# Linear jobs of a transformer layer in two 64-row lanes of TensorE

## The edit

The feature tiles hold the first half of the tokens in partitions 0 to 63 and the second half in 64 to 127, with three groups of 64 features behind one another; the weights stand in both lanes. A job with 192 features is issued for both halves at once, three products in each lane, into two banks. The transposes that make the feature tiles become products with the identity. The input tile shares its memory with another one and is loaded later, and the jobs stand at other slots.

```diff
-        xT = sb("xT", [DM, MT, S])
-        featT = sb("featT", [DM, MT, S])
+        xT = sb("xT", [2 * LANE, DC, HALF])
+        featT = sb("featT", [2 * LANE, DC, HALF])
...
-        c_tok = sb("c_tok", [P, T, D])
+        x_in = c_tok = sb("c_tok", [P, T, D])
...
+DC = D // LANE
...
-CTX_TURNED_AT, MID_TURNED_AT = 3, 12
-PROJ_AT = {4: 0, 5: 1, 6: 2}
-HIDDEN_AT = {13 + 2 * i: i for i in range(2 * FM)}
+CTX_TURNED_AT, MID_TURNED_AT = 4, 14
+PROJ_AT = {6: 0, 8: 1}
+PROJ_TILES = ((0, 1), (2,))
+HIDDEN_AT = {18: 0, 22: 1, 26: 2, 28: 3, 32: 4, 34: 5}
...
-MLP_OUT_AT = {40 + 4 * i: i for i in range(T)}
-
-X_TURNED_AT, C_TURNED_AT = 8, 57
-QUERY_AT = {9: 0, 10: 1, 11: 2, 14: 3}
-KEY_AT = {16: 0, 18: 1, 20: 2, 22: 3}
-CV_AT = {GELU_AT: range(T)}
+MLP_OUT_AT = {40: 0, 44: 1, 46: 2, 50: 3, 52: 4, 58: 5}
+
+X_TURNED_AT, C_TURNED_AT = 10, 56
+QUERY_AT = {12: 0, 16: 1}
+KEY_AT = {20: 0, 24: 1}
+CV_AT = {GELU_AT: range(T // 2)}
...
             def turn_features(ring, src):
 
+                for c in range(DC):
+                    bank = take(ring)
+                    for t in range(3):
+                        for half in range(2):
+                            last = mm(job_ps[half * LANE:(half + 1) * LANE, bank, t * P:(t + 1) * P],
+                                      src[:, half * 3 + t, c * LANE:(c + 1) * LANE], ident[0:P, 0:P])
+                    last.then_inc(bank_full, 1)
...
+            def both_lanes(ring, product, parts=1):
+
+                banks = [take(ring), take(ring)]
+                for i in range(parts):
+                    for c in range(DC):
+                        for half in range(2):
+                            last = product(i, c, half, slice(half * LANE, (half + 1) * LANE), banks[half])
+                            if i == parts - 1 and c == DC - 1:
+                                last.then_inc(bank_full, 1)
...
-            def mlp_in(ring, i):
-                m, half = divmod(i, 2)
-                bank = take(ring)
-                for k in range(MT):
-                    last = mm(job_ps[:, bank, 0:HALF], wi[:, k, m * 128:(m + 1) * 128],
-                              featT[:, k, half * HALF:(half + 1) * HALF], k == 0, k == 1)
-                last.then_inc(bank_full, 1)
...
+            def mlp_in(ring, m):
+
+                both_lanes(ring, lambda i, c, half, lane, bank: mm(
+                    job_ps[:, bank, 0:HALF], wi[lane, c, m * 128:(m + 1) * 128], featT[lane, c, :], c == 0, c == DC - 1))
```

More of the change, by code:

```diff
@@ L323 @@
 STEP_SPANS = 2 * SPANS
-PRO_JOBS = 4 + T + 4 + 4 + 4
+PRO_JOBS = 3 + T + 4 + 4 + 4
+DC = D // LANE
 MAX_FROM = 53
@@ L331 @@
 MAX_TURNED_AT = {6: 0, 30: 1, 54: 2}
-CTX_TURNED_AT, MID_TURNED_AT = 3, 12
-PROJ_AT = {4: 0, 5: 1, 6: 2}
-HIDDEN_AT = {13 + 2 * i: i for i in range(2 * FM)}
+CTX_TURNED_AT, MID_TURNED_AT = 4, 14
+PROJ_AT = {6: 0, 8: 1}
+PROJ_TILES = ((0, 1), (2,))
+HIDDEN_AT = {18: 0, 22: 1, 26: 2, 28: 3, 32: 4, 34: 5}
 GELU_AT = KINDS_SLOTS + 1
-MLP_OUT_AT = {40 + 4 * i: i for i in range(T)}
-X_TURNED_AT, C_TURNED_AT = 8, 57
-QUERY_AT = {9: 0, 10: 1, 11: 2, 14: 3}
-KEY_AT = {16: 0, 18: 1, 20: 2, 22: 3}
-CV_AT = {GELU_AT: range(T)}
-Q_SPLIT_AT, K_SPLIT_AT, C_SPLIT_AT = 15, 24, 58
-SQUARES_AT = 44
-MOMENTS1_AT, NORM1_AT, MOMENTS2_AT, NORM2_AT = 7, 10, 61, 63
+MLP_OUT_AT = {40: 0, 44: 1, 46: 2, 50: 3, 52: 4, 58: 5}
[3 more added lines that the diff above has]
+CV_AT = {GELU_AT: range(T // 2)}
+Q_SPLIT_AT, K_SPLIT_AT, C_SPLIT_AT = 17, 25, 58
+SQUARES_AT = 43
+MOMENTS1_AT, NORM1_AT, MOMENTS2_AT, NORM2_AT = 9, 11, 60, 64
 V_PLACED_AT = {2: 2, 50: 0, 62: 1}
@@ L368, in jobs_at @@
     if n:
-        jobs += 4 * (at in (CTX_TURNED_AT, MID_TURNED_AT)) + (at in PROJ_AT) + (at in HIDDEN_AT) + (at in MLP_OUT_AT)
+        jobs += DC * (at in (CTX_TURNED_AT, MID_TURNED_AT)) + (at in MLP_OUT_AT)
+        jobs += 2 * (at in PROJ_AT) + 2 * (at in HIDDEN_AT)
     if n + 1 < STEPS:
-        jobs += 4 * (at in (X_TURNED_AT, C_TURNED_AT)) + (at in QUERY_AT) + (at in KEY_AT) + len(CV_AT.get(at, ()))
+        jobs += DC * (at == X_TURNED_AT) + 4 * (at == C_TURNED_AT)
+        jobs += 2 * (at in QUERY_AT) + 2 * (at in KEY_AT) + 2 * len(CV_AT.get(at, ()))
     return jobs
@@ L378 @@
                                          initial=FIRST_JOBS))[1:]
-N_PROJ, N_MLP, N_NORM = 8, 10, 2
+N_PROJ, N_MLP, N_NORM = 2 * 4 + 4, 2 * 4 + 6, 2
 N_STACK = 2 * 2 * len(Q_PARTS)
@@ L398, in layers @@
         prob = sb("prob", [P, 3, GH, HALF])
-        x_in = sb("x_in", [P, T, D])
         resid = sb("resid", [P, T, D])
         x1 = sb("x1", [P, T, D])
-        xT = sb("xT", [DM, MT, S])
-        featT = sb("featT", [DM, MT, S])
+        xT = sb("xT", [2 * LANE, DC, HALF])
+        featT = sb("featT", [2 * LANE, DC, HALF])
         ctxt = sb("ctx", [P, T, D])
@@ L412, in layers @@
         part = [sb(f"part{i}", [DM, MT, S], F32R) for i in range(PARTS)]
-        wq, wk, wo = (sb(n, [DM, MT, D]) for n in ("wq", "wk", "wo"))
-        wcv = sb("wcv", [DM, MT, 2 * D])
-        wi = sb("wi", [DM, MT, F])
+        wq, wk, wo = (sb(n, [2 * LANE, DC, D]) for n in ("wq", "wk", "wo"))
+        wcv = sb("wcv", [2 * LANE, DC, 2 * D])
+        wi = sb("wi", [2 * LANE, DC, F])
         wo2 = sb("wo2", [128, FM, D])
         bcv = sb("bcv", [P, 2 * D])
-        bq_col, bk_col, g1_col, b1_col = (sb(n, [DM, MT]) for n in ("bq_col", "bk_col", "g1_col", "b1_col"))
+        bq_col, bk_col = (sb(n, [DM, MT]) for n in ("bq_col", "bk_col"))
+        g1_col, b1_col = (sb(n, [2 * LANE, DC]) for n in ("g1_col", "b1_col"))
         bi_col = sb("bi_col", [128, FM])
@@ L496, in load_projection @@
                 for dst, src in (
[L497 to L500, removed]
+                        *((tile[lane:lane + LANE], w[name][y].rearrange("(k p) n -> p k n", p=LANE))
+                          for tile, name in ((wq, "Wq"), (wk, "Wk"), (wcv[:, :, 0:D], "Wc"), (wcv[:, :, D:2 * D], "Wv"))
+                          for lane in (0, LANE)),
                         (bcv[:, 0:D], w["bc"][y].partition_broadcast(P)),
@@ L515, in load_mlp @@
                         (bo[:], w["bo"][y].partition_broadcast(P)),
-                        (wo[:], w["Wo"][y].rearrange("(k p) n -> p k n", p=DM)),
-                        (wi[:], w["Wi"][y].rearrange("(k p) n -> p k n", p=DM)),
+                        *((tile[lane:lane + LANE], w[name][y].rearrange("(k p) n -> p k n", p=LANE))
+                          for tile, name in ((wo, "Wo"), (wi, "Wi")) for lane in (0, LANE)),
                         (wo2[:], w["Wo2"][y].rearrange("(k p) n -> p k n", p=128)),
@@ L520, in load_mlp @@
                           for tile, name in ((g1, "g1"), (b1, "b1"), (bo2, "bo2"))),
-                        (g1_col[:], w["g1"][y].rearrange("(k p) -> p k", p=DM)),
-                        (b1_col[:], w["b1"][y].rearrange("(k p) -> p k", p=DM)),
+                        *((tile[lane:lane + LANE], w[name][y].rearrange("(k p) -> p k", p=LANE))
+                          for tile, name in ((g1_col, "g1"), (b1_col, "b1")) for lane in (0, LANE)),
                         (bi_col[:], w["bi"][y].rearrange("(k p) -> p k", p=128))):
@@ L594, in _ @@
                 load_max(n, 1)
-                if n + 2 < STEPS:
+                if (n + 2) % B == 0 and n + 2 < STEPS:
                     sp.wait_ge(bank_free, jobs_through(n, max(CV_AT)) + BANK_CREDIT)
[L597 to L601, removed]
+                    load_projection(layer_of(n + 2))
                 if n + 1 < STEPS:
@@ L615, in _ @@
                         load_c(g)
+                if n + 2 < STEPS:
+                    sp.wait_ge(bank_free, jobs_through(n, C_TURNED_AT) + BANK_CREDIT)
+                    if n + 2 >= B:
+                        sp.wait_ge(x_stored, 16 * (n + 2 - B + 1))
+                    load_input(n + 2)
                 sp.wait_ge(bank_free, jobs_through(n, max(MLP_OUT_AT)) + BANK_CREDIT)
@@ L639, in turn_features, with turn_operand @@
             def turn_features(ring, src):
+                for c in range(DC):
[5 more added lines that the diff above has]
+                    last.then_inc(bank_full, 1)
+            def turn_operand(ring, src):
                 for m in range(MT):
@@ L651, in settled, with project_t @@
                 pe.wait_ge(bank_free, ring.before + ring.count + BANK_CREDIT)
-            def project_cv(ring, t):
-                bank = take(ring)
-                for k in range(MT):
-                    last = mm(job_ps[0:P, bank, 0:2 * D], xT[:, k, t * P:(t + 1) * P], wcv[:, k, :], k == 0, k == 1)
-                last.then_inc(bank_full, 1)
-            def project_t(ring, weights, i):
-                m, half = divmod(i, 2)
[L663 to L667, removed]
+            def both_lanes(ring, product, parts=1):
[6 more added lines that the diff above has]
+                                last.then_inc(bank_full, 1)
+            def project_cv(ring, t):
+                both_lanes(ring, lambda i, c, half, lane, bank: mm(
```

(74 more changed lines are left out.)

## The computation

```python
h = tok_ref(x, w, b)                       # keep the 717 best of 1024 tokens, 8 batches
x = layernorm(h)
for i in range(4):                         # layers
    q, k, v, c = (heads(x @ W[i] + b[i]) for W, b in (q, k, v, c))   # 192 -> 12 heads x 16
    p1 = softmax(1 - cosine(c, c) + eye)
    p2 = softmax(q @ k.T / 4)
    ctx = (0.5 * p1 + 0.5 * p2) @ v
    a = layer_norm(ctx @ Wo[i] + bo[i] + x, g1[i], b1[i])
    x = layer_norm(gelu(a @ Wi[i] + bi[i]) @ Wo2[i] + bo2[i] + a, g2[i], b2[i])   # 192 -> 768 -> 192
h = h + x
h = h + experts(layernorm(h))
```

## Where the time went without the edit

| what | value |
| --- | --- |
| time, median of 3 runs | 6826.29 us (6822.12 to 6925.46) |
| profiled execution, its own time | 6865.85 us |
| its span in the trace | 6864.1 us |
| TensorE busy | 6116.5 us (89%) |
| VectorE busy | 4604.3 us (67%) |
| ScalarE busy | 3536.8 us (52%) |
| GpSimd busy | 1527.9 us (22%) |
| mean granted TensorE clock | 0.947 of full speed |

### One profiled run, no edit

The page is one execution under the profiler, slowest core; times in us unless marked ns, Lnnn a source line. Parts: engine busy times, 40 slices in busy tenths (PEclk is TensorE's granted clock), DMA queues, the critical chain, the costliest instruction groups (busy, mean ns, idle before and its releaser), DMA issues. The chain is left out here.

```text
span 6864.1 us, 111808 instructions
## 1 busy us (share of the span) xinstructions
PE 6116.5 (89%) x43101; PEld 3279.9 (48%) x43101; DVE 4604.3 (67%) x10951; ACT 3536.8 (52%) x4744; POOL 1527.9 (22%) x647
## 2 busy tenths in 40 slices
PE   0489999999989999999989999999989999998698
PEld 0245454444445554444444445444444545544456
DVE  7667666667767666666666677666766766776344
ACT  0156555555555555555555565555555665556210
POOL 3222222122222222212222222212222222221100
PEclk9899999999999999999999999999999999999777
DMA  3533222333333322333333322233333331232111
GB/s 116 115 66 69 54 50 59 63 66 74 63 74 69 69 49 46 68 67 66 63 74 69 69 53 54 55 67 66 69 74 63 69 65 45 56 62 47 28 39 32
DMA packets 205104, 432.48 MB, mean 63 GB/s; under 512 B 54077, under 2 KB 74757, under 8 KB 204469
## 3 DMA queue, kind: packets, MB, share of 16 engines
q1 hardware_dynamic: 201525, 419.29, 29.3%
q0 software_dynamic: 3072, 6.30, 0.3%
HBM read 284.18 MB, written 139.02 MB: 62 GB/s over the span
## 5 line engine op out<-in xcount | busy, mean ns | idle before, releaser
L871 ACT ACTIVATE la_prob<-la_score 120x720 f32<-120x720 f32 x4608 | 3288.1, 770 | 2665.8 <-PE la_score L631 2657.8
L993 DVE TENSOR_REDUCE la_neg_max<-la_job 120x1 f32<-120x360 f32 (+1 forms) x4608 | 2208.2, 523 | 773.9 <-PE la_job L631 765.8
L631 PE MATMUL la_out<-la_prob,la_v_aug 120*32 120x360 f32 (+1 forms) x18432 | 1702.4, 488 | 0.6 <-ACT la_prob L871 0.6
L631 PE MATMUL la_job<-la_k_stack,la_q_stack 48*120 48x360 f32 x4608 | 946.8, 346 | 82.9 <-DVE la_neg_max L993 52.6
L631 PE MATMUL la_score<-la_q_stack,la_k_stack 50*120 50x360 f32 x4608 | 937.4, 391 | 87.0 <-ACT la_prob L871 64.5
L631 PE MATMUL la_score<-la_c_stack,la_d_stack 48*120 48x360 f32 x4608 | 953.9, 393 | 42.0 <-ACT la_prob L871 36.6
L631 PEld LDWEIGHTS la_out<-la_prob,la_v_aug 120*32 120x32 f32 (+1 forms) x18432 | 491.5, 111 | 684.3 <-issue 576.6
L631 PEld LDWEIGHTS la_score<-la_c_stack,la_d_stack 48*120 48x120 f32 x4608 | 454.0, 185 | 694.2 <-ACT la_prob L871 429.9
L631 PEld LDWEIGHTS la_score<-la_q_stack,la_k_stack 50*120 50x120 f32 x4608 | 435.6, 180 | 642.0 <-ACT la_prob L871 545.4
L1190 POOL TENSOR_TENSOR la_part<-la_opT,la_part 96x1440 fp32r<-96x1440 f32 x96 | 313.2, 3263 | 1578.6 <-DVE la_part L923 1578.6
L631 PEld LDWEIGHTS la_job<-la_k_stack,la_q_stack 48*120 48x120 f32 x4608 | 535.0, 186 | 189.9 <-DVE la_neg_max L993 103.8
(11 more groups left out here) (167 smaller groups left out, 5463.6 us busy)
## 6 DMA issues: line engine op xcount, KB each, us to landing
parts_scratch<-la_part SPq DMA_DIRECT2D x192, 540.0 KB, 5.3
la_q_stack<-parts_scratch SPq DMA_DIRECT2D x576, 90.0 KB, 3.2
la_k_stack<-parts_scratch SPq DMA_DIRECT2D x576, 90.0 KB, 4.0
la_c_stack<-parts_scratch SPq DMA_DIRECT2D x576, 90.0 KB, 4.9
la_d_stack<-parts_scratch SPq DMA_DIRECT2D x576, 90.0 KB, 5.8
la_x_in<-state_scratch SPq DMA_DIRECT2D x32, 540.0 KB, 4.5
la_resid<-state_scratch SPq DMA_DIRECT2D x32, 540.0 KB, 9.4
state_scratch<-la_x SPq DMA_DIRECT2D x32, 540.0 KB, 10.4
```

Source lines behind the costliest of these rows:

```text
L631: return nc.tensor.matmul(out, a, b, start=start, stop=stop)
L871: nc.scalar.activation(prob[:, at % 3, 2 * pair:2 * pair + 2, :], score_ps[0:P, 2 * pair:2 * pair + 2, 0:HALF], ACT.Exp, scale=-1.0 if at ...
L993: nc.vector.tensor_reduce(neg_max[:, g, half, at:at + 1], keys, AX.XY, ALU.max, negate=True).then_inc(bank_free, 1)
```

## Measured

Run time went up by 2.4%.

The changed kernel takes 7008.12 us (median of 4 runs, 6992.91 to 7011.68) against 6848.63 us for the kernel before, measured beside it: 1.0242 times as long, 95% interval 1.0188 to 1.0296. The ratio and its interval leave out the one execution of the kernel before (6925.46 us) that lay over 1.5% above its fastest. Forecast were 6585 us.

A forecast was written before the change was run, and what follows sets the result against it. TensorE, busy 89% of the span, was taken to bound the 32 layer steps; 345 + 70 - 150 - 64 = about 200 us saved, taken as 240 us, for 6585 us, 8 in 10 between 6430 and 6740.

The forecast's parts named there:

- The two 64-row lanes overlap: In the five product groups, 1378.5 us busy, 3 of 4 product times remain: about 345 us less.
- the transposes of features: On TensorE, the transposes that make the feature tiles: nothing was counted for them.
- A paired job waits 0.4 us for its second bank: Ahead of 12 pairs a step outside the context and value projection, TensorE stands still some 0.4 us: about 150 us lost.
- Jobs moved away from their producers: On TensorE, most waits on copied features and some ahead of the output projection go: about 70 us less.
- The projection of context and values neither wins nor loses: There three pairs follow one another and wait for banks, so its quarter, 64 us, is not won.
- Bank waits may partly hide behind ScalarE: On TensorE, part of the bank waits may be hidden, so 240 us was taken instead of about 200 us.
- lanes that do not overlap: Float32 products: six run where four did, 690 us more, about 7450 us; slower by over 2% was given 0.11.

## Review

### Why the prediction was wrong

The forecast was 6585 us, 240 us faster; the kernel became 160 us slower (7008 against 6849 us). The main cause is that a job for both lanes claims two of the three PSUM banks that it shares with the row maxima, and fills both at once. Three runs show it. The kernel before with the moved slots alone took 6872 us, as long as without them (6865 us). With those slots and the double claim, its products still one after the other, it took 7158 us, 286 us more. And the changed kernel with the second bank claimed one product later, and nothing else different, took 6775 us, 233 us less, which turns 2.4% slower into 1.4% faster.

| kernel | time, us | TensorE's waits for banks, us | mean of a step, us |
| --- | --- | --- | --- |
| before | 6849 to 6869 | 68 | 191.9 |
| before, slots moved | 6872 | 199 | 190.3 |
| before, slots moved, both banks claimed at once | 7158 | 388 | 200.0 |
| the change | 7008 | 534 | 195.3 |
| the change, second bank claimed late | 6775 | 230 | 187.2 |

(The kernel before was measured beside each group of runs: 6849, 6865 and 6869 us. Waits are of one traced execution each; a step's mean is taken over 24 steps within the layers, from the starts of ScalarE's exponentials.)

Step by step:

1. *The two 64-row lanes overlap, so a quarter of the product time goes, 345 us.* Right for the products: the five groups that the change acts on went from 1378.5 to 1051.4 us busy, by 327 us. TensorE as a whole got only 231 us less busy; the transposes of features, which the forecast put at nothing, went from 180 to 209 us, and TensorE was 25 us longer busy in the expert block, at a lower clock. The Trainium skill, "TensorEngine Tiling (Array Packing)", section "PSUM Bottleneck", says that tiling speeds up TensorE but not the emptying of PSUM. This trace agrees: emptying a bank of the first MLP layer took 589 ns before and 588 ns after.

2. *A paired job waits 0.4 us for its second bank, 150 us in all.* This is the step that failed: it counted the wait ahead of a job and put the wait behind it at nothing. The part that it counted came out near. Ahead of the first MLP layer a job mostly waited 0.51 to 0.56 us, and ahead of all jobs outside the context and value projection TensorE waited 211 us for row maxima, against 70 us with the slots alone. The wait behind the job was left out: as both lanes end together, VectorE has nothing to empty until then (it was idle for 1.19 us in a slot pair that was followed), and TensorE soon needs one of the two banks for the next row maximum. There it stood still for 0.43 us, and two maxima products that otherwise run in the two lanes together started 0.74 us apart. Over the run TensorE waited 124 us for VectorE to empty banks of queries, keys and the first MLP layer, where the kernel before had 2 us; in and right behind the context and value projection it waited another 79 us (step 4). All bank waits rose from 68 to 534 us, by 466 us instead of 150: 131 us of it come with the moved slots alone, 335 us with the paired jobs, and claiming the second bank late took 304 us back. Single jobs mostly escape both waits: one bank is free when they start, and VectorE empties the first job's bank while the second one's products run.

3. *Jobs moved away from their producers give 70 us.* In the steps they gave most of it, in the time nothing. TensorE's waits for fresh features fell from 120 to 10 us in the change. With the slots alone the steps became 1.6 us shorter, some 50 us over the layers, but the whole kernel took as long as before, 0.9997 (0.9969 to 1.0026): in the traced executions the expert block behind the layers, which the slots don't touch, took 493 us at a granted clock of 0.64 instead of 444 us at 0.73. Whether the slots cause that was not tried. A job off TensorE is also worth less than its length. In the kernel before, a slot pair with one job of the first MLP layer lasted 4.13 us and those with no job 3.35 to 3.66 us, although the job's products take 1.40 us from start to start of what follows. The pair is long anyway: its four exponentials alone take 4 x 0.77 = 3.08 us. The forecast counted each job at its full length.

4. *The projection of context and values neither wins nor loses.* It lost: its slot pair went from 10.66 to 11.96 us, 1.3 us a step, as three paired jobs follow one another and TensorE waits for the context and value banks, 62.2 us in all. With the second bank claimed late that wait was 1.3 us in all, and the slot pair 9.93 us.

5. *Bank waits may partly hide behind ScalarE, 40 us.* Nothing shows it: TensorE's waits for ScalarE's exponentials were 101 us before and 133 us after.

6. *The strongest way to a slower kernel would be lanes that do not overlap, 7450 us.* Not what happened (and its own 690 us on top of 6826 us make 7516 us); the kernel became slower by waits for banks, of which the sum had only the part ahead of a job.

Not settled is what the lanes would give if no bank had to be waited for: the late claim gives up overlap for it (1212.9 us of products instead of 1051.4), and 230 us of bank waits remain. It is 97 us faster than the kernel before with the slots alone. Of the 140 us between the traces before and after, some 25 us lie in the expert block, which the change doesn't touch:

```profile
6420.00:6864.00 444.00, 374.48 (x1252) 251.88 (x1252) 197.65 (x539) 47.47 (x41) 22.91 (x37) 0.73 0.13 36
```

is its stretch in the kernel before (length, busy time of TensorE, its loads, VectorE, ScalarE and GpSimd, then the granted clock), and in the changed kernel it is

```profile
6535.00:7004.00 469.00, 399.19 (x1252) 271.64 (x1252) 197.26 (x539) 47.49 (x41) 22.92 (x37) 0.69 0.13 34
```

with the same instructions and a granted clock of 0.69 instead of 0.73.

### What to carry to other kernels

Before work is made to run side by side, count the buffers that it then holds at the same time, and follow them in both directions: who must empty one before the job may start, and who wants one right after it ends. Two jobs that end together leave the engine that empties their banks idle first and late afterwards; staggering them, by claiming each buffer only when its own first instruction needs it, brought back 233 us here for three lines of code. And an instruction taken out of a slot gives back only what that slot is longer than its other engines need: a job of 1.40 us made its slot pair 0.5 to 0.8 us longer here.

### What the runs showed of the hardware

- Float32 products in two lanes of 64 rows overlap nearly in full: eight records of the first MLP layer one after the other took 2.69 us, twelve in two lanes 2.09 us (2714.80 to 2716.89), 336 against 174 ns for a record.
- Row maxima set between the two value products of each slot pair made the kernel before 16% slower (7945 us). Part of it is the clock: the granted clock fell to 0.834, and in a stretch at 0.51 of the full clock, near the 1.2 GHz level, eight value records took 1.43 us instead of 0.81 us. That stretch began between 2276 and 2277 us of the trace (1.00 before, 0.50 after); right before it TensorE had stood still four times for ScalarE, 0.23, 0.23, 0.70 and 0.24 us. What made the clock fall was not tried. Another part is there at the full clock too: a slot pair without a job lasted 3.84 us instead of 3.35 us.
- The Trainium skill, "TensorEngine Tiling (Array Packing)", section "Key Properties", says that a change of the tiling mode drains TensorE. In that run each pass from maxima to value products is one more change between row lanes and column strips, and at the full clock 0.36 us went by from the start of two maxima to the start of the values behind them (2311.58 to 2311.94), against 0.26 us to score products (2312.68 to 2312.94); that the drain is the reason was not tried.
- The same expert block, with the same 1252 products, took 444 us at a granted clock of 0.73, 469 us at 0.69 and 493 us at 0.64 (the kernel before, the change, the slots alone; one execution each). Its code is the same in all three; what set the clock was not tried.
